# Spreading the heads' vectors with one-row products, the heads' rows by DMA, and a new order in a two-layer graph network

### What does this kernel compute?

```python
# x: (32, 256, 256), adj: (256, 256); four heads of width 256
h = relu(layernorm(x))
Wh = einsum('bnf,hfo->bhno', h, W_heads)
f1 = einsum('bhno,ho->bhn', Wh, a[:, :O]);  f2 = einsum('bhno,ho->bhn', Wh, a[:, O:])
e  = f1[:, :, :, None] + f2[:, :, None, :]          # leaky, slope 0.01, then masked by adj
head = einsum('bhnm,bhmo->bhno', softmax(e), Wh)    # elu, the four heads side by side
# the same attention once more with W_out and a_out ("merge"), a feed-forward block,
# a residual and a layer norm, then one more attention layer ("last") and a residual
```

### Which lines change?

1. The heads' vectors are loaded as one row for each head, into partitions 0, 32, 64 and 96. `spread_a` becomes one fp32 product of one row of ones (1 x 128) with one row of the vectors (1 x 512) for each head. `turn_a` and `keep_a` are gone.
2. The heads' weights are loaded by four DMAs of 256 KB with a semaphore each, where two DMAs of 512 KB loaded two heads each. `whole` computes one head's half of its bank after the other.
3. `BY_DMA` goes from empty to graphs 1 to 3. For these, `row` of the four heads (8 transposes) is replaced by `rows`: 2 transposes that give a tile of 4 rows, a copy by ScalarE (`rows_keep`), a DMA to DRAM, and four DMAs that broadcast a row each over 128 partitions. `scores` then reads on-chip memory where it read PSUM.
4. The clock-keeping products at the start use a tile of ones, made before the identity; TensorE waits for that tile alone, and only `turn_x` of graph 0 waits for the identity. A third group of three such products stands near the end.
5. All tables of order and of PSUM places are new.

```diff
-IDLE_PRODUCTS = (5, 1)
+IDLE_PRODUCTS = (5, 1, 3)
 TENSOR = {
     "keep_clock 0": (0,),
-    "turn_a": (1,),
-    "keep_clock 1": (2,),
-    "spread_a 1": (3,),
-    "spread_a 2": (4,),
-    "spread_a 0": (5,),
-    "turn_x m1": (6, None, None, None),
-    "turn_x m0": (7, None, None, None),
-    "spread_a 3": (8,),
-    "whole 0 1": (9,),
+    "spread_a 3": (1,),
+    "spread_a 0": (2,),
+    "spread_a 2": (3,),
+    "spread_a 1": (4,),
+    "turn_x m1": (5, None, None, None),
+    "keep_clock 1": (6,),
+    "whole 0 1": (7,),
+    "turn_x m0": (8, None, None, None),
...
-    "row h1": (14, 28, 49, 76),
+    "row h1": (14, None, None, None),
+    "rows": (None, 22, 41, 58),
...
-BY_DMA = ()
+BY_DMA = (1, 2, 3,)
...
-            heads = W_heads.rearrange("(i h) (p k) o -> i p h (k o)", h=2, k=K)
-            for i in range(PAIRS):
-                load(raw_pairs[i].rearrange("p h k o -> p h (k o)"), heads[i], loaded_heads[i])
+            heads = W_heads.rearrange("h (p k) o -> h p (k o)", k=K)
+            for h in range(H):
+                load(raw_pairs[h // 2][:, h % 2].rearrange("p k o -> p (k o)"), heads[h], loaded_heads[h])
...
+            nc.gpsimd.memset(ones[:], 1.0).then_inc(constants_made, 1)
...
-            load(a_rows[:], a_heads.rearrange("h (r p) -> (h r) p", p=P), loaded_a)
+            load(a_rows[0:P:P // H, :], a_heads, loaded_a)
...
-                    nc.tensor.matmul(spare, ident[:], ident[:], start=True, stop=True)
+                    nc.tensor.matmul(spare, ones[:], ones[:], start=True, stop=True)
...
-            def spread_a(h):
-
-                freed(pe, f"spread_a {h}", 0)
-                pe.wait_ge(*a_kept.whole("keep_a", 0))
-                spread(a_cols, 4 * h, 4, bank(f"spread_a {h}", 0), a_spread)
+            def spread_a(h):
+
+                quarter = slice(P // H * h, P // H * h + 1)
+                freed(pe, f"spread_a {h}", 0)
+                pe.wait_ge(loaded_a, 16)
+                nc.tensor.matmul(bank(f"spread_a {h}", 0), ones[quarter, :], a_rows[quarter, :], start=True, stop=True
+                                 ).then_inc(a_spread.on["pe"], 1)
```

More of the change, by code:

```diff
@@ new lines @@
+    "spread_a 3": (1,),
[6 more added lines that the diff above has]
+    "turn_x m0": (8, None, None, None),
+    "whole 1 1": (9,),
+    "whole 0 0": (10,),
+    "fcol": (11, None, None, None),
+    "row h2": (12, None, None, None),
+    "row h0": (13, None, None, None),
+    "row h1": (14, None, None, None),
+    "turn_x": (None, 15, 28, 46),
+    "row h3": (16, None, None, None),
@@ new lines @@
+    "whole 1 0": (17,),
+    "values 5": (None, 18, 36, 53),
+    "values 2": (None, 19, 35, 55),
+    "values 1": (None, 20, 37, 59),
+    "turn h2": (21, 48, 62, 81),
+    "rows": (None, 22, 41, 58),
+    "values 4": (None, 23, 39, 61),
+    "values 3": (None, 24, 33, 54),
+    "values 0": (None, 25, 40, 56),
+    "turn h1": (26, 38, 57, 80),
+    "attend h2": (27, 52, 65, 86),
+    "turn h3": (29, 42, 68, 83),
+    "turn h0": (30, 47, 66, 72),
+    "attend h1": (31, 43, 64, 85),
+    "attend h0": (32, 50, 70, 76),
@@ new lines @@
+    "attend h3": (34, 45, 73, 88),
+    "merge 1": (44, 71, 78, 92),
+    "merge 0": (49, 67, 77, 93),
+    "row merge": (51, 74, 82, 95),
+    "turn merge": (60, 79, 89, None),
+    "attend merge": (63, 84, 91, None),
+    "ffn_up": (69, 87, 94, None),
+    "ffn_down": (75, 90, 97, None),
+    "turn_x1": (96, 98, 114, None),
+    "last_values 0": (99, 106, 116, 123),
+    "turn merge m0": (None, None, None, 100),
+    "last_values 1": (101, 105, 117, 124),
+    "turn merge m1": (None, None, None, 102),
@@ new lines @@
+    "attend merge m0": (None, None, None, 103),
+    "attend merge m1": (None, None, None, 104),
+    "row last": (107, 113, 119, 126),
+    "ffn_up m0": (None, None, None, 108),
+    "ffn_up m1": (None, None, None, 109),
+    "ffn_down m0": (None, None, None, 110),
+    "ffn_down m1": (None, None, None, 111),
+    "turn last": (112, 118, 125, None),
+    "attend last": (115, 121, 127, None),
+    "turn_x1 m0": (None, None, None, 120),
+    "turn_x1 m1": (None, None, None, 122),
+    "keep_clock 2": (128,),
@@ L95 @@
+    "turn last m1": (None, None, None, 129),
+    "turn last m0": (None, None, None, 130),
+    "attend last m1": (None, None, None, 131),
+    "attend last m0": (None, None, None, 132),
 }
 SCALAR = {
-    "w_hi 0 1": (0,),
-    "w_hi 0 0": (1,),
-    "whole_x m1": (2, None, None, None),
+    "whole_x m1": (0, None, None, None),
+    "w_hi 0 1": (1,),
+    "w_hi 0 0": (2,),
     "w_hi 1 0": (3,),
@@ L167 @@
-    "x1_keep m0": (None, None, None, 171),
-    "turn_hi last m0": (None, None, None, 178),
-    "turn_hi last m1": (None, None, None, 179),
+    "whole_keep 0 1": (6,),
+    "whole_keep 0 0": (7,),
+    "whole_keep 1 1": (8,),
+    "scores h2": (9, 53, 74, 98),
+    "scores h1": (10, 38, 69, 106),
+    "scores h0": (11, 57, 72, 99),
+    "x_hi": (None, 12, 31, 67),
+    "scores h3": (13, 39, 70, 100),
+    "exps h2": (14, 58, 80, 107),
+    "exps h1": (15, 42, 75, 112),
+    "value_hi 5": (None, 16, 48, 76),
@@ new lines @@
+    "whole_keep 1 0": (17,),
+    "value_hi 2": (None, 18, 45, 79),
+    "exps h0": (19, 59, 87, 102),
+    "rows_keep": (None, 20, 52, 82),
+    "exps h3": (21, 43, 91, 118),
+    "o_hi 1": (22,),
+    "turn_hi h2": (23, 66, 88, 130),
+    "value_hi 1": (None, 24, 55, 111),
+    "value_hi 3": (None, 25, 61, 81),
+    "scale h3": (26, 50, 95, None),
+    "value_hi 4": (None, 27, 56, 115),
+    "scale h0": (28, None, None, None),
+    "turn_hi h1": (29, 49, 83, 128),
+    "value_hi 0": (None, 30, 62, 86),
@@ new lines @@
+    "elu_exps h2": (32, 78, 97, 137),
+    "turn_hi h0": (33, 65, 96, 110),
+    "o_hi 0": (34,),
+    "clip h2": (35, None, None, 140),
+    "turn_hi h3": (36, 54, 105, 133),
+    "elu_exps h1": (37, 64, 93, 134),
+    "elu_exps h0": (40, 84, 104, 120),
+    "clip h1": (41, 68, 109, 135),
+    "elu_exps h3": (44, 63, 113, 142),
+    "clip h0": (46, None, None, 127),
+    "clip h3": (47, None, 114, 144),
+    "split_hi h0": (51, 92, 116, 136),
+    "merge_keep 1": (60, 108, 125, 147),
+    "merge_keep 0": (71, 101, 122, 149),
@@ new lines @@
+    "scores merge": (73, 119, 129, 151),
+    "exps merge": (77, 121, 132, 153),
+    "turn_hi merge": (85, 126, 141, None),
+    "split_hi h3": (None, 89, 117, 145),
+    "split_hi h1": (None, 90, None, 138),
+    "elu_exps merge": (94, 131, 146, None),
+    "ffn_relu": (103, 139, 150, None),
+    "scale merge": (None, 123, None, None),
+    "scale h1": (None, None, None, 124),
+    "split_hi h2": (None, None, None, 143),
+    "add_b2": (None, None, 148, None),
+    "x1_keep": (152, 156, 173, None),
@@ new lines @@
+    "scale merge m1": (None, None, None, 154),
+    "turn_hi merge m0": (None, None, None, 155),
+    "turn_hi merge m1": (None, None, None, 157),
+    "last_keep 1": (158, 164, 175, 182),
+    "last_keep 0": (159, 165, 176, 181),
+    "elu_exps merge m0": (None, None, None, 160),
+    "clip merge m0": (None, None, None, 161),
+    "elu_exps merge m1": (None, None, None, 162),
+    "clip merge m1": (None, None, None, 163),
+    "scores last": (166, 172, 178, 184),
+    "ffn_relu m0": (None, None, None, 167),
@@ L170 @@
+    "add_b2 m1": (None, None, None, 168),
+    "ffn_relu m1": (None, None, None, 169),
+    "exps last": (170, 174, 180, 185),
+    "turn_hi last": (171, 177, 183, None),
+    "x1_keep m0": (None, None, None, 179),
+    "turn_hi last m1": (None, None, None, 186),
+    "turn_hi last m0": (None, None, None, 187),
 }
 VECTOR = {
[L172 to L180, removed]
+    "stats x m1": (0, None, None, None),
+    "aggregate x m1": (1, None, None, None),
+    "var_eps x m1": (2, None, None, None),
+    "stats x m0": (3, None, None, None),
+    "aggregate x m0": (4, None, None, None),
+    "var_eps x m0": (5, None, None, None),
+    "norm_x m1": (6, None, None, None),
+    "fold_heads 0 0": (7,),
@@ new lines @@
+    "var_eps x": (None, 19, 35, 55),
+    "make_mask 0": (20,),
+    "norm_x": (None, 22, 42, 78),
+    "split_folds 0": (23,),
+    "mask_and_min h2": (24, 73, 94, 129),
+    "x_lo": (None, 25, 49, 90),
+    "mask_and_min h1": (26, 54, 89, 133),
+    "mask_and_min h0": (27, 76, 95, 125),
+    "invert h2": (28, 80, 103, 140),
+    "mask_and_min h3": (29, 56, 91, 127),
+    "scale h2": (30, 82, 104, 148),
+    "value_lo 5": (None, 31, 67, 98),
+    "value_lo 2": (None, 32, 65, 100),
+    "fold_out 4": (34,),
@@ new lines @@
+    "invert h1": (36, 60, 96, 143),
+    "fold_out 1": (37,),
+    "scale h1": (38, 62, 97, None),
+    "invert h3": (39, 64, 115, 153),
+    "fold_out 6": (40,),
+    "invert h0": (41, 79, 109, 128),
+    "value_lo 3": (None, 44, 88, 120),
+    "fold_out 3": (45,),
+    "fold_out 7": (46,),
+    "fold_out 5": (47,),
+    "fold_out 0": (48,),
+    "value_lo 0": (None, 51, 83, 107),
+    "elus h2": (52, 108, 134, 173),
+    "value_lo 1": (None, 53, 75, 151),
+    "split_hi h2": (57, 110, 136, None),
@@ new lines @@
```

(180 more changed lines are left out.)

357 lines of the change are left out of this document (32 added, 325 removed).

### What does the profiler show before the change?

The page is one execution under the profiler, slowest core; times in us unless marked ns, Lnnn a source line. Parts: engine busy times, 40 slices in busy tenths (PEclk is TensorE's granted clock), DMA queues, the critical chain, the costliest instruction groups (busy, mean ns, idle before and its releaser), DMA issues.

```text
span 139.7 us, 2967 instructions; the slowest of 8 cores (137.9 to 139.7 us)
## 1 busy us (share of the span) xinstructions
PE 132.2 (95%) x897; PEld 120.8 (86%) x897; DVE 116.8 (84%) x426; ACT 107.8 (77%) x295; POOL 38.1 (27%) x46
## 2 busy tenths in 40 slices
PE   5999999999889999999999999999999999998871
PEld 5884779988778999999999999999989999987660
DVE  0599699999999999899895978588999747999662
ACT  4071699999988999998987899587776179895770
POOL 2369204000796460099000000002031303135000
PEclk9999999999999999999999999999999999999999
DMA  5899963100000000000000000000000000000313
GB/s 94 177 298 323 285 90 46 49 2 0 2 0 5 0 0 5 0 0 0 2 5 0 2 0 5 0 0 0 0 0 5 0 2 2 0 5 0 118 43 139
DMA packets 5054, 5.95 MB, mean 43 GB/s; under 512 B 928, under 2 KB 3376, under 8 KB 5040
## 3 DMA queue, kind: packets, MB, share of 16 engines
q1 hardware_dynamic: 5008, 5.77, 15.3%
q10 hardware_dynamic: 32, 0.01, 0.0%
HBM read 4.73 MB, written 1.05 MB: 41 GB/s over the span
## 4 chain that ended last, share of the span: by engine, by line
PE 60%; DVE 19%; ACT 11%; issue 4%; DMA 2%; POOLq 0%; POOL 0%; DVEq 0%; ACTq 0%
PE ps L1472 32%; PE ps L1526 5%; PE ps L1592 4%; PE ps L1647 4%; PE ps L1554 4%; DVE work L1268 3%; PE ps L1484 3%; PE ps L1668 2%; DMA a_rows<-in_L_gnn_a_heads 2%; ACT work L963 2%; DVE work L1282 2%; ACT work L970 2%; DVE x1n L1145 2%; PE ps L1507 2%; DVE work L1309 2%
## 5 line engine op out<-in xcount | busy, mean ns | idle before, releaser
L847 POOL TENSOR_TENSOR cat_lo<-work,cat_hi 128x512 fp32r<-128x512 f32 x8 | 10.8, 1359 | 29.8 <-DVE cat_hi L1317 21.6
L1472 PE MATMUL ps<-Wo_lo,cat_hi 128*128 128x258 f32 x64 | 18.8, 294 | 0.0
L1472 PE MATMUL ps<-Wo_hi,cat_lo 128*128 128x258 f32 x64 | 18.1, 283 | 0.0
L1472 PE MATMUL ps<-Wo_hi,cat_hi 128*128 128x258 f32 x64 | 18.0, 281 | 0.0
L1268 DVE CUSTOM_DVE_ANT_0 work<-work,mask_first 128x256 f32<-128x256 f32 x36 | 17.0, 516 | 0.0
L970 ACT ACTIVATE work<-work,row_min_h 128x256 f32<-128x256 f32 x32 | 16.7, 552 | 0.1
L1004 ACT ACTIVATE work<-ps 128x512 f32<-128x512 f32 (+1 forms) x21 | 12.3, 602 | 3.5 <-PE ps L1554 2.1
L1472 PE MATMUL ps<-probsT_lo,val_hi 128*128 128x256 f32 x48 | 14.6, 305 | 0.2 <-DVE val_lo L1111 0.2
L963 ACT ACTIVATE work<-ps,fcol_heads 128x256 f32<-128x256 f32 x32 | 13.5, 511 | 0.8 <-PE ps L1507 0.8
L1309 DVE SCALAR_TENSOR_TENSOR work<-work,ps 128x512 f32<-128x512 f32 (+1 forms) x21 | 13.5, 654 | 0.2
L1472 PE MATMUL ps<-Wv_lo,hT_hi 128*128 128x344 f32 x36 | 13.3, 369 | 0.4 <-DVE work L1309 0.4
(11 more groups left out here) (149 smaller groups left out, 395.9 us busy)
## 6 DMA issues: line engine op xcount, KB each, us to landing
x_in<-in_x SPq DMA_DIRECT2D x4, 256.0 KB, 8.0
work<-in_L_gnn_W_heads SPq DMA_DIRECT2D x2, 512.0 KB, 6.9
work<-in_L_gnn_W_out SPq DMA_DIRECT2D x3, 256.0 KB, 8.3
out<-x_in SPq DMA_DIRECT2D x3, 256.0 KB, 2.1
adj_sb<-in_adj SPq DMA_DIRECT2D x1, 256.0 KB, 8.6
y_centred<-in_L_gnn_W_out SPq DMA_DIRECT2D x1, 256.0 KB, 9.1
late<-in_L_gnn_a_out SPq DMA_DIRECT2D x1, 256.0 KB, 9.0
Wu<-in_L_gnn_w SPq DMA_DIRECT2D x1, 256.0 KB, 8.3
```

The source lines that it names most:

```text
L847: nc.gpsimd.tensor_tensor(lo, src, hi.bitcast(F32), ALU.subtract).then_inc(finished.on["pool"], 1)
L1472: ins = nc.tensor.matmul(out_ap, l, r, start=first and i == 0, stop=final and i == 2)
```

### What were the times without the change?

| | |
|---|---|
| time, median of 3 | 141.31 us (141.26 to 141.40) |
| the profiled execution: its own time | 141.52 us |
| its span on the slowest core (core 6) | 139.7 us |
| spans of the eight cores | 137.9 to 139.7 us |
| granted TensorE clock | 0.997 to 1.000 |
| TensorE (PE) busy | 132.2 us, 95% |
| VectorE (DVE) busy | 116.8 us, 84% |
| ScalarE (ACT) busy | 107.8 us, 77% |
| GpSimd (POOL) busy | 38.1 us, 27% |
| DMA queue 1 | 5.77 MB, 15.3% of 16 engines' span |

### What happened to the run time?

New time over old: 1.0133, so slower.

The changed kernel takes 143.28 us (142.79 to 143.46, four runs) beside 141.36 us for the kernel before in the same comparison: the ratio is 1.0133, with a 95% interval of 1.0097 to 1.0168. It is slower by 1.9 us, outside the predicted range. The profiled execution took 143.36 us, with a span of 141.2 us on core 7. Ratios and intervals, here and in the experiments, leave out executions over 1.5% slower than the fastest of the same kernel or with one die slowed.

A forecast was written before the change was run, and what follows sets the result against it. TensorE was taken to bound the later graphs (50 to 80 us) and VectorE graph 1's stretch (20 to 50 us). From 141.3 us, 1.4 for the rows, 0.8 for the start and 0.2 for the last stage gave 138.9 us, range 137.2 to 141.2.

The forecast's parts named there:

- the predicted range: Whole kernel's time: 137.2 to 141.2 us, around a forecast of 138.9 us; chance of faster by over 0.2%: 0.83.
- Do the four one-row products overlap in quarters of the array?: Spreading at the start: if they overlap, x is turned at about 6.7 us and the products start near 8.4 us.
- The feared serial case: Start: one-row products run serially, eight records take 8 us, time about 142.5 us; chance of slower by over 0.2%: 0.12.
- The products start 1.0 us earlier, of which 0.8 us counts: Start of TensorE: spreads begin at about 4.1 us, heads' products near 8.4 instead of 9.42 us; 0.8 us counted.
- the sum: Whole kernel: 141.3 - 1.4 - 0.8, and 0.2 more for the last stage's order, giving 138.9 us.
- The rows it used: TensorE's start: vectors spread from 5.13 to 7.92 us, x turned at 7.71, first heads' product at 9.42 us.
- The heads' rows by DMA take 2.0 to 2.5 us off TensorE, of which 1.4 us stays: Graphs 1 to 3: 24 row transposes go, 6 come, at 0.11 to 0.14 us each; 1.4 us gain stays.
- the third that was to be lost in VectorE's full stretch: Graph 1's stretch, 20 to 50 us, VectorE busy 29.97 of 30: about a third of the rows' gain is lost.
- The order of the last stage brings 0.2 us, and the new order of the start nothing either way: Last stage: its order gains 0.2 us; start: the sum has no term for its new order.
- the sign: Last stage: its order was forecast as a gain, of 0.2 us.

### Why was the prediction wrong?

The main cause is that TensorE reaches its fast rate late, and the one-row products are what holds it back. The heads' products begin 1.4 us earlier, but with the slow rate they take 7.2 us instead of 5.3 to the folded column product `fcol`, so that this starts 0.5 us later than before. TensorE starts at its 1.2 GHz level, and with sixteen full transposes among its first work seven of eight cores had the 2.4 GHz level at 5.2 to 7.6 us; with four one-row products in their place it came at 9.4 to 11.8 us. Ten full products in place of five at the start, which is pure extra work, brought it back to 4.2 to 6.3 us and took the median core from 140.3 to 138.3 us (138.6 in the kernel before). The spreading put alone into the kernel before made it 3.8 us slower (145.05 us beside 141.27), 2.1 us of that between the same two steps.

A second loss is as large, and it is the new order's: from `fcol` to the first product of the values of graph 1 the changed kernel takes 6.6 us instead of 3.4; 2.1 us of that stand on the cores whose clock never fell. With the early fast rate of the ten full products it still took 5.5 us in the median, which is why that run came only 0.3 us under the kernel before. The old spreading put back left this as it was and gave only 0.6 us back in the median core, as its heads' products begin 1.2 us later.

The Trainium skill, page "TensorE: Matmul & The Clock Gate", in "Part 1: The HAM clock gate (the "warmup" mystery)", says that the throttled state is the default and that activity releases it. The trace agrees that the rate is low first and rises: the same records take 0.47 us each early and 0.23 us each later. One-row products in an unbroken row did not raise it in these runs: behind 3.8 us of them it rose at 12.8 us.

Point by point:

- **Do the four one-row products overlap in quarters of the array?** Right. Their eight records take 2.09 us; a product that stood alone took 2.07 us for its two records. The Trainium skill, page "TensorEngine Tiling (Array Packing)", "Key Properties", says that tiles can load weights and multiply in parallel, and this agrees. The feared serial case, with x turned near 12 us and 142.5 us in the end, did not happen: x is turned at 6.0 us in the median. That its time lies near the measured one is chance.
- **The products start 1.0 us earlier, of which 0.8 us counts.** This is the first step that failed. Measured: they start 1.4 us earlier in the median, and `fcol`, the end of that work, 0.5 us later, since the sum carried TensorE's rate over unchanged from the kernel before. The rows it used came from core 6, the one core of that execution that had a late fast rate itself, so the early rate of the other seven, which the change took away, was never in view. With more full products at the start the median core fell to 138.3 us; with each one-row product issued twice instead it rose to 141.9 us, and the fast rate came at 10.6 to 12.9 us.
- **The heads' rows by DMA take 2.0 to 2.5 us off TensorE, of which 1.4 us stays.** More of it stays than forecast, as far as the runs show. From the first product of the values of graph 1 to the last group of `ffn_up` (the feed-forward block's first products) of graph 2 the kernel before takes 92.0 us and the changed one 89.5 us, and all runs with the changed order lie at 89.4 to 89.8 us. The kernel before with the new spreading alone has 91.9 us, so the gain is not the spreading's. The DMA was not tried apart from the new order, so that the 2.5 us are the transposes' is argued from their size, not shown; the third that was to be lost in VectorE's full stretch is not missing.
- **The order of the last stage brings 0.2 us, and the new order of the start nothing either way.** This is the second step that failed: the start's order was a term put at nothing without a reason, and it costs 3.2 us. The normalising of graph 1 stands behind the copy of `fcol` on VectorE, and TensorE waits 0.36 us for the copy and 0.63 us for the normalised x, on every core. The two cores that keep their clock take 5.4 us from `fcol` to the values, against 3.3 us. On the other six the granted clock then falls to the 1.2 GHz level for 3.4 us, and they take 6.7 to 6.8 us. Over four executions 12 of 32 cores had the fall, and they are at 140.8 us in the median, the others at 140.0 us. With four steps of the start moved toward the order of before, and one into another bank, no core had the fall, but the kernel took 142.93 us, since TensorE then waited 1.0 us for a bank that ScalarE was still reading. What the order of before is worth in the changed kernel therefore stays unmeasured.
- In the last stage the sign was wrong. From the last `ffn_up` group of graph 2 to the end the changed kernel takes 27.4 us in place of 26.2, and it takes 27.4 with the old spreading too. On every core 0.5 us of it lies between the last two groups of attention products (3.0 us in place of 2.5), where the third group of clock-keeping products stands, 0.83 us long. But the kernel before with the one-row spreading alone takes 27.0 us, with 2.5 us there, so something else lengthens this stage too. No run isolates it.

The account on the milestones of TensorE, in medians over the cores of the profiled execution: 1.9 us lost between the first heads' product and `fcol`, less the 1.4 us by which it starts earlier; 3.2 us lost from there to the values; 2.5 us gained in the middle; 1.2 us lost at the end. That is 2.4 us together. The slowest core's span grew by 1.5 us only (139.7 to 141.2), as the slowest core before was the one with the late rate. The time grew by 1.9 us, because it lies 2.2 us above that span in the changed kernel and 1.8 us in the kernel before; what fills these 0.4 us no view shows.

What stays open: no kernel here was faster than before in the time, which is that of the slowest core. With ten full products the median core was 138.3 us, 0.3 us under the kernel before, but in three of four executions one core took 141.8 to 142.1 us. In the run with the old spreading put back, the one traced core of that kind (142.9 us) had its fast rate at 13.5 us. That the others had the same is likely and not shown. The repair of the start's order together with ten full products did not combine either: its clock fell again, and it took 144.38 us.
